# A graph-attention and mixture-of-experts kernel with another prologue, rstd by logarithm and exponential, the split of b2 on POOL, and tables loaded by hand

## The edit

- **Prologue.** PE turns and projects group 1 ahead of the first scores, and group 2 right behind them; the second scores stand ahead of attend(0), as in all later iterations. `keep_busy` there is 4 products and not 8 and 8. ACT's copies and DVE's steps follow. `copy_wh(0)` waits no more for POOL's constants, since the column of ones in `wh` is now filled by DVE. SP loads x of groups 3 and 4 and adj of group 2 ahead of the experts.
- **rstd in the loop.** ACT takes the logarithm of the variance and the exponential of -0.5 times it (`rough_rstd`), and DVE makes one Newton step in four small operations (`exact_1` to `exact_4`), which stand between the x1 operations of the next group. POOL's power remains for the x of groups 0 to 3 alone, and `sort_rows` sends all 8 DMAs of a group at once.
- **b2** is split by POOL, in eight operations behind the four powers.
- **Tables.** ACT loads the set natural_log_exp_and_others at the start, and Gelu's right behind the table of tiles. In the loop `exp_router` stands behind the copies of xT.

Cut to its core (line numbers are those of the files):

```diff
@@ sync
+            load_x(3)
+            b2_v = b2.rearrange("(o e) d -> o e d", o=1)
...
+            load_adj(2)
+            load_x(4)
             sp.dma_start(experts[:, :, 0:B1], W1.rearrange("e d h -> d e h")).then_inc(experts_loaded, 16)
...
-            load_x(3)
-            load_x(4)
-            for g in range(2, NG):
+            for g in range(3, NG):
                 load_adj(g)
-                if g + 3 < NG:
-                    load_x(g + 3)
+                if g + 2 < NG:
+                    load_x(g + 2)
@@ gpsimd
-            nc.gpsimd.memset(wh[:, :, :, WK:WK + 1], 1.0)
...
-            for i in range(NG):
-                if i >= 2:
-                    pool.wait_ge(place_step, PL * (i - 1))
-                    sort_rows((i - 2) * GB, (i - 2) * GB + 4)
-                rstd_of(i)
-                if i >= 2:
-                    sort_rows((i - 2) * GB + 4, (i - 1) * GB)
...
+            nc.gpsimd.memset(experts[:, :, B2C:WCOLS], 0.0).then_inc(b2_step, 1)
+            pool.wait_ge(b2_loaded, 48)
...
+            nc.gpsimd.tensor_tensor(b2_rest[:, :, :], b2_raw[:, :, :], b2_part[:, :, :], ALU.subtract).then_inc(b2_step, 1)
...
+            for g in range(NG):
+                pool.wait_ge(place_step, PL * (g + 1))
+                sort_rows(g * GB, (g + 1) * GB)
@@ scalar
-                    act.wait_ge(rstd_ready, g - 3)
+                    act.wait_ge(rstd_step, RS * (g - 4) + RS)
...
-                if g == 0:
-                    act.wait_ge(consts, 14)
...
+            def rough_rstd(i):
+                w = GB if i + 4 >= NG else 2 * GB
+                act.wait_ge(ln_step, LN * i + LN)
+                nc.scalar.activation(log_var[:, 0:w], stat[:, 5, 0:w], ACT.Ln).then_inc(log_ready, 1)
+                act.wait_ge(log_ready, i + 1)
+                nc.scalar.activation(rough[:, 0:w], log_var[:, 0:w], ACT.Exp, scale=-0.5).then_inc(rough_ready, 1)
...
+            nc.scalar.preload_act_table_set("natural_log_exp_and_others")
...
+                if i >= 1:
+                    rough_rstd(i - 1)
                 if i + 2 < NG:
                     copy_wh(i + 2)
...
+            nc.scalar.preload_act_table(ACT.Gelu)
             normalise(0)
@@ vector
+            def exact_1(i):
+                w = GB if i + 4 >= NG else 2 * GB
+                dve.wait_ge(rough_ready, i + 1)
+                nc.vector.tensor_tensor(newton[:, 0, 0:w], stat[:, 5, 0:w], rough[:, 0:w], ALU.mult).then_inc(rstd_step, 1)
...
             def rows_and_first(i):
                 h = i - 1
                 row_sums(i, 0)
+                exact_1(h)
                 x1(i, 0)
+                exact_2(h)
                 x1(i, 1)
+                exact_3(h)
                 x1(i, 2)
+                exact_4(h)
                 row_sums(i, 1)
                 gate_sum(h)
...
+            nc.vector.memset(wh[:, :, :, WK:WK + 1], 1.0)
+            stats_at_start(1)
+            split_s(0)
+            stats_at_start(2)
+            split_s(1)
...
+            exact_1(NG - 1)
+            exact_2(NG - 1)
+            exact_3(NG - 1)
+            exact_4(NG - 1)
             gate_sum(NG - 1)
@@ tensor
             turn_x(0)
             project(0)
-            keep_busy(8)
-            score(0)
+            keep_busy(4)
             turn_x(1)
             project(1)
-            keep_busy(8)
+            score(0)
+            turn_x(2)
+            project(2)
             for i in range(NG):
-                if 1 <= i and i + 1 < NG:
+                if i + 1 < NG:
                     score(i + 1)
                 attend(i)
-                if i == 0:
-                    score(1)
-                    turn_x(2)
-                    project(2)
```

More of the change, by code:

```diff
@@ L101, in build @@
         minus_mean = sb("minus_mean", [P, GB, 2])
+        log_var = sb("log_var", [P, 2 * GB])
+        rough = sb("rough", [P, 2 * GB])
+        newton = sb("newton", [P, 3, 2 * GB])
         rstd = sb("rstd", [P, 2, 2 * GB])
@@ L164, in build @@
         rstd_start_ready = sem("rstd_start_ready")
-        rstd_ready = sem("rstd_ready")
+        log_ready = sem("log_ready")
+        rough_ready = sem("rough_ready")
+        rstd_step = sem("rstd_step")
         mask_ready = sem("mask_ready")
@@ L209, in build @@
         LN = 4
+        RS = 4
         RT = 20
@@ L242, in _ @@
             sp.dma_start(gb_row[:, :], gate_b.rearrange("(o e) -> o e", o=1).broadcast_to([P, E])).then_inc(gb_loaded, 16)
+            load_x(3)
+            b2_v = b2.rearrange("(o e) d -> o e d", o=1)
+            sp.wait_ge(filled, 2)
+            for k in range(3):
+                sp.dma_start(b2_raw[32 * k:32 * k + 1, :, :], b2_v).then_inc(b2_loaded, 16)
+            load_adj(2)
+            load_x(4)
             sp.dma_start(experts[:, :, 0:B1], W1.rearrange("e d h -> d e h")).then_inc(experts_loaded, 16)
@@ L443, in _ @@
             copy_wh(0)
+            copy_xT(1, 0)
+            copy_xT(1, 1)
             copy_s(0)
+            copy_wh(1)
             copy_scores(0, 0)
             copy_scores(0, 1)
-            copy_xT(1, 0)
-            copy_xT(1, 1)
+            copy_xT(2, 0)
+            copy_xT(2, 1)
             make_mask(1)
             for i in range(NG):
-                if 1 <= i and i + 1 < NG:
+                if i + 1 < NG:
                     copy_s(i + 1)
                 exp(i)
-                if 1 <= i and i + 1 < NG:
+                if i + 1 < NG:
                     copy_scores(i + 1, 0)
@@ L475, in _ @@
                     copy_xT(i + 3, 1)
+                if i >= 1:
+                    exp_router(i - 1)
                 if i + 2 < NG:
                     make_mask(i + 2)
+            rough_rstd(NG - 1)
             copy_rank(NG - 2)
@@ L827, in _ @@
             stats_at_start(0)
+            nc.vector.memset(wh[:, :, :, WK:WK + 1], 1.0)
[3 more added lines that the diff above has]
+            split_s(1)
+            for h in range(2):
+                leaky(0, h)
+                row_max(0, h)
+            stats_at_start(3)
             dve.wait_ge(consts, 14)
             dve.wait_ge(gb_loaded, 16)
-            stats_at_start(1)
-            split_s(0)
-            softmax_shift(0)
             for i in range(NG):
@@ L840, in _ @@
                     gates(0)
-                    split_s(1)
-                    stats_at_start(2)
-                    stats_at_start(3)
-                    softmax_shift(1)
+                else:
+                    rows_and_first(i)
+                if i + 1 < NG:
+                    softmax_shift(i + 1)
+                if i + 2 < NG:
+                    split_s(i + 2)
+                if i == 0:
                     for k in range(GB):
```

102 lines of the change are left out of this document (37 added, 65 removed).

## What the kernel has to compute

```
n = layernorm(x)                                   # over the 128 features
Wh = n @ W ;  s1 = Wh @ a1 ;  s2 = Wh @ a2
e  = leaky_relu(s1[:, None] + s2[None, :], 0.2)
x1 = x + softmax(where(adj > 0, e, -9e15)) @ Wh
n1 = layernorm(x1)
probs = softmax(n1 @ gate_w + gate_b) ; top 2 of 8
out = x1 + sum over the two experts: p * (gelu(n1 @ W1[e] + b1[e]) @ W2[e] + b2[e])
```

## Baseline

| what | us |
|---|---|
| median of 3 runs (lowest, highest) | 411.04 (409.86, 411.43) |
| the profiled execution, its own time | 405.03 |
| its span on the core | 403.0 |
| busy in the span: PE, PEld, DVE, ACT, POOL | 317.4, 284.4, 242.9, 244.7, 187.6 |
| mean granted clock of PE, as a share of full | 0.873 |

### One profiled run, no edit

One profiled execution on the slowest core, in us unless ns is written; L12 is line 12 of the kernel. 1 busy time (PEld: TensorE's weight loads), 2 busy tenths in 40 slices (PEclk: granted clock), 3 DMA queues, 4 the chain that ended last, 5 costly groups with the idle time before them and its releaser, 6 DMA issues.

```text
span 403.0 us, 9305 instructions
## 1 busy us (share of the span) xinstructions
PE 317.4 (79%) x2354; PEld 284.4 (71%) x2362; DVE 242.9 (60%) x1003; ACT 244.7 (61%) x779; POOL 187.6 (47%) x204
## 2 busy tenths in 40 slices
PE   7496797798775572210999999999999999999990
PEld 4274675675653461100999999899999999999980
DVE  4226879789788687640266565555566565565550
ACT  3354576576574320001888788787787877888850
POOL 5701410276766578772144444444444444444441
PEclk9868789969896865555899999999999999999996
DMA  7943003246921111111112222222222212212100
GB/s 206 306 124 85 21 0 107 66 119 140 164 50 47 34 36 47 54 55 47 38 46 58 53 59 58 65 57 64 54 69 61 61 47 51 57 51 57 47 3 0
DMA packets 42231, 27.85 MB, mean 69 GB/s; under 512 B 5224, under 2 KB 40070, under 8 KB 42182
## 3 DMA queue, kind: packets, MB, share of 16 engines
q1 hardware_dynamic: 37222, 18.69, 19.8%
q0 software_dynamic: 4960, 8.58, 7.2%
HBM read 16.78 MB, written 12.23 MB: 72 GB/s over the span
## 4 chain that ended last, share of the span: by engine, by line
PE 49%; POOL 18%; DVE 11%; issue 9%; DMA 6%; ACT 3%; SPq 1%; POOLq 0%; ACTq 0%; DVEq 0%
PE at_ps L1149 20%; PE wh_ps L1128 17%; POOL sorted_rows L319 12%; POOL rstd L328 4%; PE at_ps L1147 3%; DMA xt<-sorted_rows 3%; PE q_ps L1118 2%; DMA out_x<-o_sb,xt 2%; PE wh_ps L1018 2%; DVE rows L587 2%; DVE bn L607 1%; DVE bn L615 1%; ACT wh L381 1%; DVE lrelu L560 1%; PE q_ps L1042 1%
## 5 line engine op out<-in xcount | busy, mean ns | idle before, releaser
L346 POOL DMA_INDIRECT out_x<-o_sb,xt x91 | 89.0, 978 | 121.1 <-DVE o_sb L951 119.8
L500 ACT ACTIVATE hid<-wh_ps,pair_w 128x128 f32<-128x128 f32 x364 | 103.6, 369 | 16.9 <-PE wh_ps L1128 16.8
L1149 PE MATMUL at_ps<-experts,hid 128*128 x728 | 111.4, 288 | 0.0
L1128 PE MATMUL wh_ps<-xnT,pair_w 128*128 128x128 f32 x728 | 98.8, 279 | 0.0
L1149 PEld LDWEIGHTS at_ps<-experts,hid 128*128 128x128 f32 x728 | 95.9, 192 | 2.6
L1128 PEld LDWEIGHTS wh_ps<-xnT,pair_w 128*128 128x128 f32 x728 | 90.0, 195 | 0.2
L319 POOL DMA_INDIRECT sorted_rows<-rows,pos x64 | 63.3, 989 | 33.6 <-issue 17.3
L961 DVE COPY pair_w<-experts 128x258 f32 x182 | 54.2, 298 | 31.0 <-issue 18.4
L948 DVE SCALAR_TENSOR_TENSOR o_sb<-at_ps,xt 128x128 f32<-128x128 f32 x91 | 31.9, 351 | 67.3 <-PE at_ps L1149 67.1
L509 ACT ACTIVATE xn<-xt 128x128 f32<-128x128 f32 x91 | 44.5, 489 | 29.5 <-DMA xt<-sorted_rows 29.2
L1147 PE MATMUL at_ps<-experts,ones_bf 65*128 x182 | 40.9, 225 | 2.1 <-ACT hid L500 2.0
(11 more groups left out here) (170 smaller groups left out, 390.0 us busy)
## 6 DMA issues: line engine op xcount, KB each, us to landing
xt<-sorted_rows SPq DMA_DIRECT2D x91, 66.5 KB
xin<-in_x SPq DMA_DIRECT2D x8, 512.0 KB, 4.6
adj_sb<-in_adj SPq DMA_DIRECT2D x8, 512.0 KB, 5.4
sorted_rows<-no_row SPq DMA_DIRECT2D x1, 1862.0 KB, 19.0
out_x<-o_sb,xt POOLq DMA_INDIRECT x91
experts<-in_L_ffn_W SPq DMA_DIRECT2D x1, 1024.0 KB, 6.8
experts<-in_L_ffn_W SPq DMA_DIRECT2D x2, 512.0 KB, 8.3
sorted_rows<-rows,pos POOLq DMA_INDIRECT x64
```

Of the source, the lines that this page charges most:

```text
L346: nc.gpsimd.indirect_dma_start(out=out_v, out_offset=bass.IndirectOffsetOnAxis(ap=xt[:, n % XR, TOK:TOK + 1].bitcast(I32), axis=0), in_=o_ ...
L500: last = nc.scalar.activation(hid[:, n % WR, q, :], wh_ps[:, n % WR, q * P:(q + 1) * P], ACT.Gelu, bias=pair_w[:, n % WR, k, B1 + c:B1 + c ...
L1128: last = nc.tensor.matmul(wh_ps[:, n % WR, q * P:(q + 1) * P], pair_w[:, n % WR, k, c * P:(c + 1) * P], xnT[:, n % 2, :], start=True, stop ...
L1149: last = nc.tensor.matmul(at_ps[:, n % 2, cols], hid[:, n % WR, k * HC + c, :], experts[:, bass.ds(e, 1), W2C + c * P:W2C + (c + 1) * P], ...
```

## Forecast, written ahead of the run

It took PE's expert stage and, in the first stage, POOL's sort as binding; prologue 12.4, loop 1.4, group 7 and sort 3.2 and tables 1.0 sum to 18.0, so 411.04 - 18.0 = 393.0 us, range 385 to 401.

## On the chip

The edit saved 5.1% of the run time.

The changed kernel takes **387.31 us** (median of 4 runs, 386.72 to 390.45) against 410.45 of the kernel before (4 runs, 405.21 to 411.43): a ratio of 0.949, 95% interval 0.938 to 0.960. All ratios leave out executions that took over 1.5% more than the fastest one of the same kernel. Its profiled execution took 387.73 with a span of 385.7, against 405.03 and 403.0.

What follows compares the result with a forecast made beforehand.

Steps and rivals of the forecast that it cites:

- prologue: Start up to DVE's first reciprocal of group 1: at 46.4 instead of 58.78, 12.4 us won, bounds 6.5 and 14.7.
- loop, R(1) to R(7): DVE's first reciprocals of groups 1 to 7: power waits of 4.3 saved, less Newton operations and new chain; net 1.4 us.
- group 7 and sort: Group 7's first reciprocal to group 5's last places, 0.7 us won; from there to the sort's end, 2.5 won.
- tables: Gelu's table load moves from ahead of the first `hid` into ACT's wait for rows: 1.0 us won, bounds 0 and 1.28.
- I take it to stay: Base of the forecast: the 6.0 us by which the runs' median exceeded the profile stays, so 393.0 instead of 387.0.
- R(0) = 33.5: DVE's first reciprocal of group 0 stays at 33.5 us, taken between a fast sum of 31.9 and a slow 37.2.
- The step to R(1): From group 0's to group 1's first reciprocal on DVE: 12.9 us, from an ordinary 13.61 less 0.7 of router steps.
- Price 0: Moving the b2 split from DVE to POOL neither gains nor costs time; POOL was taken to be free there.
- A slower clock in the prologue: Rival: with fewer fillers PE falls to half its clock through the prologue and the loop wins nothing; 400.6, chance 0.20.
- the time at the full clock, 385: Rival: fast prologue, and DVE's 3.86 us wait for PE at group 6 shrinks by 3; 26 won, 385, chance 0.19.
- The sort did not take it all: Rival: POOL's sort eats the whole gain, which needs 1.8 us per transfer; time 411, chance 0.03.
- The stores in the expert stage: Rival: loads waiting for earlier tiles' stores slow the expert stage; 0.20 us per tile eats 18 us, up to 419, chance 0.03.

Runs made afterwards that it cites:

- the second profile of before: The kernel before the change, run again with no edit: median 410.02 us over 10 runs, profiled execution 410.94.
- the late split: Changed kernel with b2 split by DVE behind the table of tiles instead of by POOL: 386.49 us, ratio 0.948.
- The early split on DVE: Changed kernel with b2 split by DVE, in its idle stretch ahead of group 0's first reciprocal, instead of by POOL: 386.94 us, ratio 0.946.
- the second profile of the changed kernel: The changed kernel run again with no edit, beside the follow-up kernels: 389.77 us, ratio 0.949.
- without fillers: Changed kernel without the four filler products on PE (`keep_busy(4)`) between projecting group 0 and turning group 1: 389.96 us, ratio 0.943.

## Review

### Why the prediction was right, and where it was off

The range held the time and the sign was right; the forecast lay 5.7 us above it. Against the profile the sum of 18.0 met 17.3. That is partly luck: the two profiles of each kernel, taken crosswise, lie 15.3, 17.3, 21.3 and 23.3 us apart, and terms that were too large and too small made up for each other. By its steps:

| step | forecast | measured, profile to profile |
|---|---|---|
| prologue, R(1) 58.78 to | 46.4, 12.4 won | 48.53, 10.25 won |
| loop, R(1) to R(7) | 1.4 | 86.66 to 84.96: 1.7 |
| group 7 and sort | 0.7 + 2.5 | 0.93 + 2.42 |
| tables | 1.0 | 0.64 |
| rest of the expert stage | 0 | 1.4 |

- **The base failed.** "I take it to stay" was the step that moved the forecast from 387.0 to 393.0. The 6 us by which the runs lay above the profile were no constant around it; they were the kernel before's own spread, mostly in its first stage, where the change works. Against the second profile of before the prologue is worth 13.4 us (61.94 to 48.53), the loop 2.8, group 7 and sort 3.4 and the rest 3.8: 23.3 by the spans, close to the 23.1 of the medians. Part of the old prologue's cost is time at the low clock: from 16 us to R(1) the mean granted clock is 0.76 over 42.8 us and 0.69 over 45.9 in the two profiles of before, and 0.77 over 32.5 in the changed kernel, so 20 and 28 us at the low level (my estimate, from two levels of 0.50 and 1.00) became 15.
- **The prologue.** R(0) = 33.5 was 33.87, but not by its parts. The scores started at 17.17, not 18.1, and PE then stood 0.76 for their copies, which I had not counted. The "slow" 4.57 for turn and projection had been read at a mean clock of 0.69; at 0.52 they took 6.03 (20.88 to 26.91). The 3.57 from 55.21 to R(1), which the fast sum uses, had been read at 0.53; at the full clock the late split has 2.43 (29.21 to 31.64). So the two ends lie further apart than I had them, about 30.8 and 38.6, and the hit between them is luck. The step to R(1) missed: 14.66 for 12.9. Of the 2.2 to the late split's 12.45, 1.3 are POOL's hold on the leaky operation and 0.9 go with the clock; among the four kernels without the hold the step is 12.45 to 15.13.
- **"Price 0" for b2 failed**, by the sign that I had named: operations of DVE and POOL that grow beside each other. I had asked when POOL is free and not whom its operations hold up. The trace of the changed kernel has the same hold ahead of the split too: an 8-column DVE operation that alone takes 0.17 takes 1.84 us from 11.78 and ends 0.04 behind POOL's operation on the selector (13.58). In all five profiles in which POOL splits b2 right behind its powers, as the change does, group 1's leaky operation takes 2.14 to 3.34 us; in the five others with the new prologue, 1.28. The sort's end lies 2.0 us earlier with the late split and 2.5 with the early one, each from one pair of profiles and with the clock's share in it; no place that I tried is free on both sides, and early on DVE comes nearest.
- **The loop** was sized about right against the first profile (1.7 for 1.4); two waits of 0.36 and 0.43 for the exponential are what I gave the new chain. The four Newton operations cost what I counted: R(1) to the leaky operation behind it, where no wait stands in either kernel, went from 3.64 (58.78 to 62.42) to 4.06. With everything else changed, the power costs more in the loop, 3.56, all in one group at the low clock.
- **The chain.** The four lines of the expert stage are 42 of the 72 points named in the earlier trace rows, nearer three fifths than two thirds; the sum doesn't use it.
- **Group 7 and the sort** held to 0.2 us, and the order of transfers was as said, but for P(4), which binds too.
- **Tables**: 0.64, between the bounds of 0 and 1.28. Against the second profile of the changed kernel it is 0.91, so a quarter to half of the load lies beside PE. In the run without the preload the load starts 0.03 us behind the operation before it, and `hid` 0.01 behind the load. So the 1380 ns of drain that the Trainium skill adds ("ScalarE: Activation LUTs", section "What ACT_TABLE_LOAD costs") does not show in this trace.
- **The rivals.** A slower clock in the prologue did happen, in the profiled execution without fillers; the time at the full clock, 385, is what the kernels with b2 elsewhere come near, but not by that way: the step to R(6), which should have lost 3 us, is 16.18 for 16.86. The sort did not take it all: its pace stayed at 1.27. The stores in the expert stage did not slow: that stage took 215.7 and 217.4 us behind the sort, against 217.7 and 219.5 before, so the 1.4 in the table lie within the spread.

**What stays open.** In the five profiles with POOL's split at that place, the granted clock falls to 0.50 to 0.57 again where PE does group 0's transposes and attention (30 to 32, without fillers 32 to 34); in four of the five others it stays at 1.00 between 30 and 32, and R(0) is at 31.5 to 31.7 in the three of those where DVE is free. The early split on DVE has 0.50 there as well, so POOL's activity isn't needed for it. These runs don't tell what is. Nor do they tell what sets the clock between the leaky operation and R(1), which moves that step by up to 2.7 us.

### What to carry to other kernels

Before work is moved to POOL, list what DVE runs beside it: here DVE's operations with both inputs in SBUF, and one of 16 columns with a single input, waited to the end of each of POOL's casts and subtractions, and POOL's transfers waited for DVE's casts. Put such work where DVE is idle or reads PSUM, or keep it on DVE in an idle stretch. And sum against a profile only with the spread of the runs beside it: here the quick profile of before hid 6 us of the gain.

### What the runs showed of the hardware

- A 16-column DVE operation of 0.17 us took 2.03 beside a POOL subtraction, ending 0.04 us behind it; DVE operations on PSUM beside the same POOL operations kept 0.34.
- POOL's indirect transfer took 1.47 and 1.55 us instead of 0.96 beside DVE's casts, and 0.95 beside DVE's copy of one partition without a change of type.
- POOL needs 1.03 us for a cast of 65 x 1024 and 2.13 for a subtraction; DVE 0.69 and 1.21. I had taken 1 and up to 4 for POOL.
- The same kernel got different clocks in its prologue in two executions: R(1) of the kernel before came at 58.78 with a mean granted clock of 0.76 from 16 us on, and at 61.94 with 0.69.
- The stretch from group 1's leaky operation to R(1), where DVE waits for PE, took from 8.27 us at a mean granted clock of 0.87 to 10.96 at 0.57.
